# Two banks for the side work, softplus' end in two tasks, a reordered beginning and four banks for the last results

### What does this kernel compute?

```python
mod = (silu(c) @ wmod).reshape(16, 6, 1, 256)
sa, ca, ga, sb, cb, gb = (mod[:, j] for j in range(6))
ga, gb = [(2 * (m >= 0) - 1) * maximum(abs(m), 0.25) for m in (ga, gb)]
h = layernorm(x) * (1 + ca) + sa
# attention: chunks of 64 rows, mask = exp-decay on j <= i (distance clipped at 0, so 1)
q, k, v = (h @ w.T + b for each)            # 16 heads x 128
beta = softplus(h @ b_w.T + b_b)
out = ((l2norm(q) @ l2norm(k).T) * mask) @ (beta * v)
x = x + ga * ((out * silu(h @ og_w.T)) @ o_w.T + o_b)
h = layernorm(x) * (1 + cb) + sb
p = softmax(h @ gate_w.T); combine = top-6 of p, renormalised
y = sum_e combine[e] * ((silu(h @ w1[e].T) * (h @ w3[e].T)) @ w2[e].T) + shared swiglu(h)
x = x + gb * y
```

### What does the change do?

The diff does these things:

- In every step but those with t = 2, the PSUM tasks of slot 0 use `out_ps`, and all others use `misc`, so that neighbouring slots take different banks.
- Weight tasks (prep, tile) are no longer put into a slot that holds a second-layernorm split.
- The last three operations of softplus become a task "sum" of its own, one slot or more behind "soft". The tasks of the first layernorm of supertile 1 start one slot later, and its two transposes stand at step 2.
- In the prologue the first layernorm's normalisation stands ahead of the copy of the modulation on VectorE, its two transposes (now in two banks) ahead of the weight transposes on TensorE, and its split between the two parts of the Q weights.
- The load of the next x is issued ahead of the weight loads that share its step.
- The last four `final` tasks use four banks, and the three later ones wait for no earlier sum.
- The first down products wait for the attention's last scores and gate only at the second supertile.

```diff
@@ -75,7 +75,8 @@
 
     def first_norm(s, *places):
         for at, task in zip(places, (("stats", "a", s), ("norm", "a", s), ("turn", "a", s, 0), ("turn", "a", s, 1),
-                                     ("split", "a", s), ("beta", s), ("exp", s), ("one", s), ("log", s), ("soft", s))):
+                                     ("split", "a", s), ("beta", s), ("exp", s), ("one", s), ("log", s), ("soft", s),
+                                     ("sum", s))):
             put(*at, *task)
 
     ROUTE = (("delta",), ("x1", 0), ("x1", 1), ("stats",), ("norm",), ("turn", 0), ("turn", 1), ("split",), ("logits",),
@@ -87,7 +88,8 @@
     put(0, 0, "one", 0)
     put(0, 0, "log", 0)
     put(0, 1, "soft", 0)
-    first_norm(1, (0, 0), (0, 1), (1, 0), (2, 0), (2, 1), (2, 1), (3, 0), (3, 0), (3, 1), (4, 0))
+    put(0, 1, "sum", 0)
+    first_norm(1, (0, 1), (1, 0), (2, 0), (2, 1), (3, 0), (3, 0), (3, 1), (4, 0), (4, 1), (5, 0), (5, 1))
 
     for q in range(1, NQ):
         for a in range(2):
@@ -99,8 +101,8 @@
         for a in range(2):
             n = 32 * q + 18 + 4 * a
             first_norm(2 * (q + 1) + a, *((n + u, p) for u, p in ((0, 0), (1, 0), (1, 1), (2, 0), (2, 1), (2, 1), (4, 0),
-                                                                  (4, 1), (5, 0), (5, 1))))
-    free = lambda n, p: (n % TS, p) != (1, 1) and not any(t[0] in CHUNKS for t in side[n, p])
+                                                                  (4, 1), (5, 0), (5, 1), (6, 1))))
+    free = lambda n, p: (n % TS, p) != (1, 1) and not any(t[0] in CHUNKS or t[:2] == ("split", "f") for t in side[n, p])
     for g in range(1, NG):
         todo = [(kind, c) for kind in range(5) for c in range(KC)]
         for n in range(max(8 * (g - 1), 1), 8 * g + 2):
@@ -274,11 +276,16 @@
         order += [("final", NQ - 1, a, half) for a in range(2) for half in range(2)]
         chunk_at = {t: j for j, t in enumerate(t for t in order if t[0] in CHUNKS)}
 
-        second = {t for n in range(N) if n % TS in (3, 0) for t in side[n, 1] if t[0] in CHUNKS}
+        second = {t for n in range(N) if n % TS != 2 for t in side[n, 0] if t[0] in CHUNKS}
+        second.add(("turn", "a", 0, 1))
         bank_at = {t: sum((v in second) == (t in second) for v in list(chunk_at)[:j]) for t, j in chunk_at.items()}
         side_bank = {t: (out_ps, side_freed[1]) if t in second else (misc, side_freed[0]) for t in chunk_at}
-        added_by = {t: (n + 1) // TS - 1 for n in range(N) for t in side[n, 1] if t in second}
-        second_by = [sum(t in second for v in range(n) for p in range(2) for t in side[v, p]) for n in range(N + 1)]
+        added_by = {t: (n + 1) // TS - 1 for n in range(N) for t in side[n, 0] if t in second}
+        second_by = [1 + sum(t in second for v in range(n) for t in side[v, 0]) for n in range(N + 1)]
+
+        last_final = [("final", NQ - 1, a, half) for a in range(2) for half in range(2)]
+        for t, own in zip(last_final, (misc, out_ps, *proj_ps)):
+            side_bank[t] = (own, side_freed[own is not misc])
         norm_at = {t[1:3]: j for j, t in enumerate(t for t in order if t[0] == "norm")}
         staged = []
         for t in order:
@@ -463,7 +470,7 @@
             norms = sorted(norm_at, key=norm_at.get)
             for v, (kind, s) in enumerate(norms):
                 if v and ("norm", kind, s) in last_use:
-                    coming.setdefault(last_use.get(("norm", *norms[v - 1]), -1), []).append(("x", kind, s))
+                    coming.setdefault(last_use.get(("norm", *norms[v - 1]), -1), []).insert(0, ("x", kind, s))
 
             def prefetch(n):
                 for t in coming.get(n, ()):
@@ -635,8 +642,11 @@
                 return mm
 
             def chunk(task):
+                if task in last_final[1:]:
+                    pe.wait_ge(hid_done, NU)
+                    return side_bank[task][0]
                 after(pe, side_bank[task][1], bank_at[task])
-                if task in second:
+                if task in added_by:
                     after(pe, added, 2 * added_by[task])
                 return side_bank[task][0]
 
@@ -739,18 +749,19 @@
             def boot_chunk(kind, h):
                 j = 2 * kind + h
                 after(pe, boot_lo, boot_before[j])
+                if j == 4:
+                    pe.wait_ge(side_freed[1], 1)
                 pe.wait_ge(boot_loaded[kind], 16)
                 for r in range(HG):
                     at = h * 512 + r * P if kind == O else r * H + h * P
                     mm = pe.transpose(boot_ps[j][:, r * P:(r + 1) * P], boot_nat[kind][:, at:at + P], ident)
                 mm.then_inc(boot_turned, 1)
 
-            boot_chunk(Q, 0)
-            boot_chunk(Q, 1)
-            do(("turn", "a", 0, 0))
-            boot_chunk(K, 0)
-            do(("turn", "a", 0, 1))
-            boot_chunk(K, 1)
+            for h in range(KC):
+                do(("turn", "a", 0, h))
+            for kind in (Q, K):
+                for h in range(KC):
+                    boot_chunk(kind, h)
             boot_chunk(V, 0)
             boot_chunk(V, 1)
             do(("beta", 0))
@@ -868,10 +879,12 @@
                 if m == 0:
                     for h in range(KC):
                         after(pe, y_scaled[h], 2 * (q - 1) + a + 1)
-                    pe.wait_ge(qt_copied, N)
-                    pe.wait_ge(kt_copied, N)
-                    pe.wait_ge(masked, N)
-                    pe.wait_ge(gated_done, N)
+                    if a == 0:
+                        pe.wait_ge(qt_copied, N)
+                        pe.wait_ge(kt_copied, N)
+                    else:
+                        pe.wait_ge(masked, N)
+                        pe.wait_ge(gated_done, N)
                 pe.wait_ge(hid_hi_done, u + 1)
                 for h in range(KC):
                     at = slice(2 * H + h * P, 2 * H + (h + 1) * P)
@@ -1023,12 +1036,12 @@
                 act.wait_ge(boot_turned, j + 1)
                 act.activation(to, boot_ps[j][:, :], ACT.Copy).then_inc(boot_hi, 1)
 
+            do(("turn", "a", 0, 0))
+            do(("turn", "a", 0, 1))
             boot_part(Q, 0)
+            do(("split", "a", 0))
             boot_part(Q, 1)
-            do(("turn", "a", 0, 0))
             boot_part(K, 0)
-            do(("turn", "a", 0, 1))
-            do(("split", "a", 0))
             boot_part(K, 1)
             boot_part(V, 0)
             boot_part(V, 1)
@@ -1193,6 +1206,8 @@
                                              op0=ALU.add, op1=ALU.subtract).then_inc(soft_step, 1)
                     dve.wait_ge(soft_step, 4 * s + 1)
                     dve.reciprocal(soft[0][:, :], soft[0][:, :]).then_inc(soft_step, 1)
+                elif kind == "sum":
+                    s = task[1]
                     dve.wait_ge(soft_step, 4 * s + 2)
                     dve.tensor_tensor(soft[1][:, :], soft[1][:, :], soft[0][:, :], ALU.mult).then_inc(soft_step, 1)
                     dve.wait_ge(soft_step, 4 * s + 3)
@@ -1281,12 +1296,12 @@
             dve.tensor_copy(b_wt[:, :, :].rearrange("p c b -> p (c b)"), proj_ps[0][:, n:2 * n])
             dve.tensor_copy(gate_wt[:, :, :].rearrange("p c b -> p (c b)"), proj_ps[0][:, 2 * n:3 * n]).then_inc(t_copied, 1)
             do(("stats", "a", 0))
+            do(("norm", "a", 0))
             dve.wait_ge(mod_ready, 1)
             dve.tensor_copy(mod[:, 0:4, :].rearrange("p w b -> p (w b)"), proj_ps[1][:, 0:4 * B]).then_inc(gained, 1)
             dve.wait_ge(gained, 1)
             gain = mod[:, CA * KC:(CA + 1) * KC, :]
             dve.tensor_scalar(gain, gain, 1.0, None, ALU.add).then_inc(gained, 1)
-            do(("norm", "a", 0))
 
             def boot_part(kind, h):
                 j = 2 * kind + h
```

### What did one profiled run look like?

How to read it: one execution, slowest core, us unless ns; L and a number is a source line. 1 busy time by engine, 2 the same in 40 slices (tenths; PEclk the granted TensorE clock), 3 DMA queues, 4 the chain that set the end, 5 groups by cost and what they waited for, 6 DMA issues and landing times.

```text
span 2236.4 us, 34024 instructions
## 1 busy us (share of the span) xinstructions
PE 2174.6 (97%) x11420; PEld 1836.5 (82%) x11420; DVE 1189.0 (53%) x2171; ACT 1029.2 (46%) x3284; POOL 537.3 (24%) x540
## 2 busy tenths in 40 slices
PE   6999999999999999999999999999999999999998
PEld 5788888788888887888888888788888888888887
DVE  4455565555555555564555444555555545545554
ACT  4555555555555554565655544333422333233232
POOL 2333334333434343443443433000000000000000
PEclk8999999999999999999999999999999999999999
DMA  7464451543543534441331240343334233323221
GB/s 228 168 190 160 159 160 37 152 159 89 155 132 101 171 125 127 152 140 57 128 100 58 90 151 1 123 170 109 108 114 165 99 105 128 135 99 112 93 98 62
DMA packets 191884, 274.66 MB, mean 123 GB/s; under 512 B 99184, under 2 KB 132960, under 8 KB 191712
## 3 DMA queue, kind: packets, MB, share of 16 engines
q1 hardware_dynamic: 191712, 272.49, 38.0%
HBM read 214.79 MB, written 57.67 MB: 122 GB/s over the span
## 4 chain that ended last, share of the span: by engine, by line
PE 66%; DVE 2%; ACT 2%; issue 1%; DMA 0%; DVEq 0%; ACTq 0%; SPq 0%
PE proj_ps L634 33%; PE out_ps L634 11%; PE s_ps L881 3%; PE av_ps L881 3%; PE qt_ps L881 3%; PE kt_ps L881 3%; PE av_ps L838 3%; PE s_ps L827 2%; PE qt_ps L811 1%; PE kt_ps L816 1%; ACT squares L1049 1%; DVE gated L1359 0%; PE out_ps L659 0%; PE misc_ps L710 0%; PE misc_ps L697 0%
## 5 line engine op out<-in xcount | busy, mean ns | idle before, releaser
L634 PE MATMUL proj_ps<-w_qkv,h_t 128*128 128x512 f32 x2304 | 613.6, 404 | 20.9 <-DVE q_sb L1338 7.7
L634 PEld LDWEIGHTS proj_ps<-w_qkv,h_t 128*128 128x128 f32 x2304 | 410.7, 189 | 104.2 <-issue 17.0
L634 PE MATMUL proj_ps<-h_t,w_qkv 128*128 128x512 f32 x1800 | 443.8, 391 | 0.0
L634 PEld LDWEIGHTS proj_ps<-h_t,w_qkv 128*128 128x128 f32 x1800 | 335.9, 188 | 68.9
L591 POOL TENSOR_TENSOR inv_norm<-guarded,minus_half 128x8 f32<-128x8 f32 x128 | 209.6, 1637 | 686.6 <-DVE guarded L1351 686.5
L1040 ACT ACTIVATE q_t<-qt_ps 128x512 f32<-128x512 f32 x128 | 76.2, 596 | 312.6 <-PE qt_ps L811 312.6
L634 PE MATMUL proj_ps<-h_t,w_gate 128*128 128x512 f32 x768 | 187.8, 399 | 0.9 <-DVE v_sb L1338 0.5
L1049 ACT ACTIVATE squares<-q_sb 128x128 f32<-128x128 f32 x512 | 151.4, 298 | 67.9 <-DVE q_sb L1338 64.7
L1338 DVE TENSOR_TENSOR q_sb<-proj_ps,bias 128x512 f32<-128x512 f32 x128 | 88.3, 690 | 174.1 <-PE proj_ps L634 166.6
L634 PEld LDWEIGHTS proj_ps<-h_t,w_gate 128*128 128x128 f32 x768 | 142.6, 190 | 33.4 <-ACT gate L1063 2.8
L1049 ACT ACTIVATE squares<-k_sb 128x128 f32<-128x128 f32 x512 | 151.5, 297 | 24.0 <-DVE k_sb L1338 22.1
(11 more groups left out here) (197 smaller groups left out, 3301.5 us busy)
## 6 DMA issues: line engine op xcount, KB each, us to landing
w_qkv<-tile_scr SPq DMA_DIRECT2D x100, 768.0 KB, 4.2
w_qkv<-head_scr SPq DMA_DIRECT2D x45, 1024.0 KB, 11.0
head_scr<-stage SPq DMA_DIRECT2D x30, 512.0 KB, 3.1
w_gate<-head_scr SPq DMA_DIRECT2D x15, 1024.0 KB, 4.9
w_out<-head_scr SPq DMA_DIRECT2D x15, 1024.0 KB, 5.3
tile_scr<-stage SPq DMA_DIRECT2D x25, 512.0 KB, 3.1
x_in<-_attn_hidden_states_dram SPq DMA_DIRECT2D x16, 512.0 KB, 5.2
h_scr<-stage SPq DMA_DIRECT2D x16, 512.0 KB, 3.3
```

The lines of the kernel that those rows point to most:

```text
L634: mm = pe.matmul(out, w, y, start=(j == 0 and m == 0), stop=(3 * j + m == n - 1))
```

### How fast was the old version?

| what | value |
|---|---|
| time, median of 3 | 2238.01 us (2237.72 to 2238.96) |
| the profiled execution's own time | 2238.16 us |
| its span | 2236.4 us |
| TensorE matmuls busy | 2174.6 us, 97% |
| TensorE weight loads (overlap the matmuls) | 1836.5 us, 82% |
| VectorE busy | 1189.0 us, 53% |
| ScalarE busy | 1029.2 us, 46% |
| GpSimd busy | 537.3 us, 24% |
| mean granted TensorE clock | 0.995 of full speed |
| DMA | 274.66 MB, mean 123 GB/s |

### What was expected?

TensorE, busy for 97% of the span, was taken to set the time. Gains of 4.5 + 1 (beginning), 9 (loop) and 2 (end) sum to 16.5 us: 2238.0 - 16.5 = 2221.5 us, range 2209 to 2232 us.

### Faster or slower?

The edit saved 1.5% of the run time.

The changed kernel takes 2205.71 us (median of 4 runs, 2203.02 to 2207.58) against 2237.86 us for the kernel before (4 runs, 2237.6 to 2238.96): a ratio of 0.9854, 95% interval 0.9842 to 0.9867, so 32 us less. I had forecast 2221.5 us and at best 2209 us: the direction was right, the size half of what came.

The account below looks back on a forecast made before the run.

Parts of the forecast that it names:

- TensorE sets the time, a change pays only where it removes its idle time: Whole kernel: TensorE is busy for 97% of the span; only removing its 61.8 us idle or keeping its clock up pays.
- 9 of 23.2 us of waits in the loop: Loop: alternating banks removes most of 8.6 us; splitting softplus and moving weight tasks shortens some of 14.6; 9 us counted.
- Splitting softplus: Loop: with weight tasks off split slots, it should shorten some of TensorE's 14.6 us waiting for VectorE to free projection banks.
- The beginning, 4.5 us of a wait and 1 us of clock: Start: moving supertile 1's layernorm transpose to step 2 saves about half of 8.9 us; 1 us of 5.1 lost to clock returns.
- The end, 2 us: Last transposes: four banks remove three waits of 2.9 us; with stores crowding a little, 2 us gained.
- The way to the other side: Loop's output bank: output projection and side pieces wait for each other, costing 19 us, time about 2241 us; slower given 0.04.

### Why the kernel became twice as much faster as predicted

**The main cause.** The change gains 32 us (2237.86 to 2205.71 us), and the largest part of that comes from one condition in the placement of tasks: weight tasks no longer share a slot with the split of the second layernorm, as they did in four steps (35, 43, 67 and 75). With this condition alone the kernel before takes 2220.9 in place of 2237.4 us, 16.5 us less; with it alone taken back, the changed kernel takes 8.9 us more. The split fills both staging buffers; a weight task behind it in the same slot kept ScalarE waiting for a store, 6.0 us in each of the four steps, 23.8 us in all in its list of waits, and the squares of Q and K, V's bias on VectorE and TensorE's next projection stood behind ScalarE. With the four tasks left in their slots but staged in a third buffer, the kernel before took 10.8 us less. The rest of the 16.5 us is mainly four waits of 0.96 us for the side bank, which the weight task shared with the transpose ahead of it. These four waits also stay away with the condition taken back and the alternation of banks in place, so some 4 us can be had by either.

**"TensorE sets the time, a change pays only where it removes its idle time": right.** Its idle time fell by 25.3 us (61.8 to 36.5 us), and the recorded busy time by 5.8 us, for which no cause was found. What failed is how its idle time was priced.

**"9 of 23.2 us of waits in the loop": wrong, and the step that failed.** The prediction added TensorE's waits in the loop, 14.6 us for VectorE to free a projection bank and 8.6 us for the side bank, and counted 9 us of them, most by strict alternation of the banks. By the start of Q's bias in the two traces, the changed kernel is 2.36 us ahead at step 2 and 28.87 us ahead at the end of the loop: the loop gained 26.5 us. Two errors lie in it.

- The size was read from too short a list, and the wait that mattered was put at nothing. TensorE's matmuls list 6.9 us of waits for V's bias, and I discounted them as waits that would partly come back. The stretches with the four shared slots gained 17.5 us (about 2 us of it, work moved behind step 92). In step 35 of the kernel before the matmuls' list holds 0.96, 0.99 and 0.46 us, 2.4 us in sum, while the stretch gained 3.8 us, of which at most 0.4 us is the weight task's transposes, now elsewhere. Nor was it a side task that held VectorE up there, as the prediction had it: VectorE was itself idle for 1.97 us just before V's bias, waiting for ScalarE's squares. TensorE's weight loads have waits of their own, 11.3 us for V's bias and 12.0 us for the scores that VectorE masks; with the condition alone these came to 1.7 and 8.2 us. They overlap the matmuls' waits and cannot simply be added, and how much of the difference they carry is not shown. ScalarE's own list had the cause in one line, 23.8 us with a DMA as the releaser, and I left that engine out because it is busy for only 46% of the span.
- The cause was put in the wrong place. I had credited the alternation with most of the 8.6 us of bank waits. With the old banks and all else as changed the kernel takes 2208.6 us, 2.9 us more, which is not clear of the scatter (1.3 to 2.0 us in the profiles). That is its worth on top of the condition, which alone removes the 3.9 us of those waits at the four shared slots; what the alternation brings without it was not run.

**Splitting softplus: right in kind, not given a size of its own.** The prediction only said that it would shorten some of the 14.6 us. With softplus' last operations back in one slot the changed kernel takes 2211.4 us, 5.7 us more. Two of these operations on 64 elements took 0.94 and 0.98 us in place of about 0.22 us, because they ran beside GpSimd's scaling of Q and of V; behind them waited Q's bias and so TensorE. In the kernel before this is so in six of the eight softplus, and each of the slow operations ends 0.07 to 0.09 us behind a GpSimd operation of 1.04 us that had started before it. The multiplication's median over the eight softplus is 0.94 us in the kernel before and 0.21 us in the changed one. The Trainium skill, "SBUF — State Buffer", section "SBUF: two separate sides", says that a VectorE operation with two SBUF inputs and a GpSimd operation that reads SBUF take a shared port pair in turn, each for its whole length; the trace agrees, since the slow operations end within 0.1 us of GpSimd's.

**The beginning, 4.5 us of a wait and 1 us of clock: too high, and for the wrong reason.** The prediction took half of the 8.9 us that TensorE waited for a layernorm's transpose in step 1, which the change moves to step 2. In the profiles the changed kernel is 2.4 us ahead at step 2. The wait of 8.9 us was indeed cut to 1.7 and 3.7 us, 3.5 us less. But with the old order of the beginning put back the time is 2206.2 us, the same, although a wait of 7.3 us is back. So the new order adds nothing that can be measured to what the rest of the change gives there. With the old order the kernel is still 2.0 us ahead at step 2, and by its trace this comes above all from the load of x, for which the prediction had no term: it is issued 1.4 us earlier, ahead of two weight loads, the issue lasts 0.6 in place of 2.6 us, and the statistics start at 25.4 in place of 27.8 us. The earlier load alone was not run. Between 30 and 60 us the mean granted clock is 0.77 with either order (mean of six windows of 5 us) and 0.72 in the kernel before: the clock gave back about 1.5 us of full speed, but not through the new order.

**The end, 2 us: right.** The three waits of 2.9 us in the last transposes are gone, and the changed kernel gained 2.2 us behind step 127. VectorE's last four sums now start 0.9 us apart, at 2199.27, 2200.16, 2201.07 and 2201.97 us, in place of 1.5 us and more. From the first of the last scalings to the last sum it is 4.86 in place of 7.11 us, which is the whole 2.2 us: from step 127 up to there it is 850.1 us in both. This was not undone alone, but the two other kernels with one bank need 6.9 and 7.1 us there, and those with four banks 4.9 us. The first down product's shorter wait, 1.3 us before and 0.4 and 0.6 us after, does not show in the time.

**The way to the other side: did not come.** The fear was that the output projection and the side pieces would wait for each other in the second bank, 1.2 us in half of 32 passes, 19 us. The longest such wait in the changed kernel, for VectorE to have added the output, is the 0.8 us that the kernel before had too.

**The sum.** 16.5 us (weight tasks off the split slots), 5.7 (softplus), 2.9 (banks, not clear of the scatter), 2.0 (beginning, from the trace) and 2.2 (end, from the trace) make 29.3 of the 32.2 us. With the 8.9 us that the same condition is worth when it alone is taken back, they would make 21.7 us. The parts were taken away or added singly, so the sum need not close, and the changed kernel's own runs scatter by 4.6 us.

### What carries over to other kernels?

When a program's bottleneck engine shows many small waits, read the waits of the engines that feed it, sorted by size, and look for a DMA among their releasers: an engine that is idle for half of the span can still be in a chain, and one blocked instruction at the head of its queue holds up all that stands behind it. Such a wait is a place to look and not a price: 23.8 us of it were worth 10.8 us here. Before two tasks are put into one slot, count the buffers that they take together, with the time until a store has freed one. A small elementwise operation on VectorE with two SBUF inputs took up to four times its length here (0.94 in place of 0.22 us) when it began beside a GpSimd operation of 1.04 us, so it belongs behind whatever the bottleneck waits for.

### What did the runs show of the hardware?

- Shorter waits in the beginning moved nothing. With the old order of the beginning TensorE idled 7.3 us in one piece (26.7 to 34.0 us), with the new one 1.7 us up to 28.6 us and 3.7 us up to 34.0 us, and both reached step 2 within 0.4 us. In the changed kernel the windows of 5 us from 35 to 50 us read (stretch, length, busy by engine and count, granted clock, DMA share, GB/s)

```profile
35.00:40.00 5.00, 4.03 (x20) 3.35 (x18) 2.93 (x8) 3.62 (x14) 2.90 (x4) 0.70 0.70 193
40.00:45.00 5.00, 4.94 (x29) 4.95 (x29) 0.60 (x2) 0.00 (x0) 0.98 (x1) 0.64 0.01 2
45.00:50.00 5.00, 4.70 (x16) 3.74 (x16) 2.93 (x13) 0.60 (x1) 0.00 (x0) 0.50 0.00 0
```

  and with the old beginning

```profile
35.00:40.00 5.00, 5.00 (x19) 3.95 (x18) 0.93 (x3) 3.58 (x18) 0.00 (x0) 0.63 0.93 234
40.00:45.00 5.00, 3.92 (x36) 3.68 (x34) 1.81 (x3) 2.06 (x4) 3.88 (x4) 1.00 0.16 30
45.00:50.00 5.00, 5.00 (x22) 4.42 (x22) 2.93 (x13) 0.60 (x1) 0.00 (x0) 0.55 0.00 0
```

  A window of 0.50 is the lower level, 1.2 GHz, throughout, one of 1.00 the upper, 2.4 GHz, and those between hold a change. In the changed kernel the clock is below the upper level in every window from 30 (0.95) to 55 us (0.84), from the second wait on into the gate projection; it fell after 5 us in which TensorE was busy for 1.28 us. With the old beginning it is 0.69 from 30 to 35 us, where TensorE was busy for 1.04 us, back at the upper level from 40 to 45 us and falls again behind it, between the end of the late modulation products (46.5 us) and the gate projection.
- The changed kernel's runs scatter by 4.6 us, those of the kernel before by 1.4 us. The profile of the changed kernel with weight tasks put back into the split slots, whose beginning is that of the changed kernel, was 3.0 us ahead of it at step 2; from 45 to 50 us the mean granted clock was 0.70 there and 0.50 here.
- Each of the 13 operations on 64 elements that took 0.94 to 1.01 us in place of about 0.22 us in softplus of the kernel before ends 0.07 to 0.09 us behind a GpSimd operation on 512 elements that had started before it.
